# Fourier layers and pixel MLP: one stream of 32 columns in the mode mixing, channels inside in the transform along h, two buffers in the MLP

## What was changed

In mixing, the 32 columns of a mode are streamed once. In the transform along h, the moving operand is read with the channel inside (neighbouring columns are neighbouring words) and the mode outside, where before the mode was inside; the copy behind it reads PSUM in the new order. In the MLP, the first hidden layer has two SBUF buffers where it had one, one buffer of the second hidden layer moves into a tile that is free at the time, and the first matmul's wait for ScalarE is taken for each pair of images by itself.

```diff
-        REPEAT = 2
-        H1 = SQ[:, 0:4, :]
-        H2 = [RS[:, 0:2, :], RS[:, 2:4, :]]
+        H1 = [SR[:, 0:4, :], SR[:, 4:8, :]]
+        H2 = [SR[:, 8:10, :], YT0[:, :, :, :].rearrange("p y b x -> p (y b x)")[:, 2048:3072].rearrange("p (a n) -> p a n", n=CHUNK)]
...
-                                frm = U[side][rows, img, :, k0:k0 + 2 * HALF_KY - 1:2]
+                                frm = U[side][rows, img, :, k0:k0 + 2 * HALF_KY - 1:2].rearrange("p c k -> p k c")
...
-                                result = PS[to, bank, at:at + 2 * OCT * REPEAT].rearrange("p (r s b) -> p r s b", s=2, b=OCT)
-                                images = MB[:, ky, :, kx:kx + 17:16].rearrange("p b s -> p s b").unsqueeze(1).broadcast_to([P, REPEAT, 2, OCT])
+                                result = PS[to, bank, at:at + 2 * OCT].rearrange("p (s b) -> p s b", b=OCT)
+                                images = MB[:, ky, :, kx:kx + 17:16].rearrange("p b s -> p s b")
...
-                        if i >= 1:
-                            pe.wait_ge(fc1_act, 2 * (b + i))
                         for im in range(TILE_IMG):
+                            if i >= 1 and im % 2 == 0:
+                                pe.wait_ge(fc1_act, 2 * (b + i) - 1 + im // 2)
...
-                                mm = pe.matmul(PS[64 * s:64 * s + 64, 4 + pair, :], q("fc2"), H1[:, 2 * pair + s, :], start=True, stop=True)
+                                mm = pe.matmul(PS[64 * s:64 * s + 64, 4 + pair, :], q("fc2"), H1[k % 2][:, 2 * pair + s, :], start=True, stop=True)
...
-                            if i >= 1:
-                                act.wait_ge(fc2_mm, 2 * (b + i - 1) + pair + 1)
-                            act.activation(H1[:, 2 * pair:2 * pair + 2, :], PS[:, 2 * pair:2 * pair + 2, :], ACT.Gelu, bias=q("fc1b")).then_inc(fc1_act, 1)
+                            if i >= 2:
+                                act.wait_ge(fc2_mm, 2 * (b + i - 2) + pair + 1)
+                            act.activation(H1[i % 2][:, 2 * pair:2 * pair + 2, :], PS[:, 2 * pair:2 * pair + 2, :], ACT.Gelu, bias=q("fc1b")).then_inc(fc1_act, 1)
...
-                                frm = PS[:, BANKS[half][2 * pair + g], 0:2 * HALF_KY * CH].rearrange("p (b c k) -> p b k c", b=2, c=CH)
+                                frm = PS[:, BANKS[half][2 * pair + g], 0:2 * HALF_KY * CH].rearrange("p (b k c) -> p b k c", b=2, c=CH)
```

## The computation

```python
for i in range(LAYERS):                       # 4 layers, 12 modes along w, 12 + 12 along h
    x_ft = rfft2(h)
    out_ft[:, :, :M1, :M2] = einsum('bixy,ioxy->boxy', x_ft[:, :, :M1, :M2], w1)
    out_ft[:, :, -M1:, :M2] = einsum('bixy,ioxy->boxy', x_ft[:, :, -M1:, :M2], w2)
    h = irfft2(out_ft) + einsum('bchw,oc->bohw', h, conv_w[i]) + conv_b[i]
    h = layer_norm(h)
    if i < LAYERS - 1:
        h = gelu(h)
h = gelu(h @ fc1_w + fc1_b)                   # per pixel: 32 -> 128
h = gelu(h @ fc2_w + fc2_b)                   # 128 -> 64
h = h @ fc3_w + fc3_b                         # 64 -> 1
```

## Where the time went without the edit

| | us |
|---|---|
| median of 3 runs | 6293.59 |
| lowest and highest | 6276.37, 6297.55 |
| profiled execution | 6281.86 |
| its span | 6280.1 |
| PE busy (matmuls) | 5188.4 (83%) |
| PEld busy (weight loads) | 3082.8 (49%) |
| VectorE busy | 3442.5 (55%) |
| ScalarE busy | 3491.3 (56%) |

### Its profile

The page is one execution under the profiler, slowest core; times in us unless marked ns, Lnnn a source line. Parts: engine busy times, 40 slices in busy tenths (PEclk is TensorE's granted clock), DMA queues, the critical chain, the costliest instruction groups (busy, mean ns, idle before and its releaser), DMA issues. The chain is left out here.

```text
span 6280.1 us, 120647 instructions
## 1 busy us (share of the span) xinstructions
PE 5188.4 (83%) x48958; PEld 3082.8 (49%) x48958; DVE 3442.5 (55%) x4681; ACT 3491.3 (56%) x5936; POOL 136.6 (2%) x21
## 2 busy tenths in 40 slices
PE   1888897788997789997689988499999995678576
PEld 0576671466772367773277773133333332256222
DVE  7666756777666776666866666500000003576655
ACT  2555657456646566446665547466666664345343
POOL 0000000100000000000000000000000000000000
PEclk9999999899999899999899999799999998899799
DMA  2000010000001100001000001100000000030000
GB/s 98 31 31 1 31 52 36 31 5 27 31 1 56 38 25 31 31 1 56 32 31 31 31 1 55 36 1 2 1 1 1 1 1 1 1 33 4 1 1 16
DMA packets 46368, 140.98 MB, mean 22 GB/s; under 512 B 38033, under 2 KB 40273, under 8 KB 41041
## 3 DMA queue, kind: packets, MB, share of 16 engines
q1 hardware_dynamic: 45840, 133.08, 6.0%
HBM read 127.36 MB, written 6.98 MB: 21 GB/s over the span
## 5 line engine op out<-in xcount | busy, mean ns | idle before, releaser
L1083 ACT ACTIVATE E<-att_ps 128x512 f32<-128x512 f32 x1278 | 750.3, 593 | 376.6 <-PE att_ps L1034 376.4
L514 PE MATMUL PS<-Z,conv_now 128*128 128x128 f32 x4096 | 805.3, 278 | 12.3 <-DVE Z L639 12.3
L515 PE MATMUL PS<-tab,ZW 96*128 96x128 f32 x4096 | 804.0, 278 | 0.0
L388 PE MATMUL PS<-SR,tab 128*128 128x512 f32 x1280 | 703.6, 636 | 118.9 <-ACT SR L576 89.9
L514 PEld LDWEIGHTS PS<-Z,conv_now 128*128 128x128 f32 x4096 | 667.0, 194 | 253.0 <-issue 218.4
L1034 PE MATMUL att_ps<-queries,XP 64*64 64x512 f32 x5112 | 723.6, 597 | 34.5 <-issue 32.2
L1046 PE MATMUL att_ps<-E,XB 64*64 64x512 f32 x5112 | 720.6, 605 | 18.7 <-ACT E L1083 11.7
L639 DVE SCALAR_TENSOR_TENSOR Z<-PS,vecs_now,SR 128x512 f32<-128x512 f32 x640 | 478.5, 748 | 412.7 <-ACT SR L580 412.7
L515 PEld LDWEIGHTS PS<-tab,ZW 96*128 96x128 f32 x4096 | 632.9, 194 | 0.0
L576 ACT ACTIVATE SR<-PS,vecs_now 128x512 f32<-128x512 f32 x640 | 435.7, 682 | 215.7 <-PE PS L515 192.0
L1098 DVE COPY sums_feature<-att_ps 128x512 f32<-128x512 f32 x18 | 12.4, 691 | 937.3 <-PE att_ps L1046 937.3
(11 more groups left out here) (248 smaller groups left out, 7291.2 us busy)
## 6 DMA issues: line engine op xcount, KB each, us to landing
WS<-in_spec SPq DMA_DIRECT2D x16, 4608.0 KB, 14.6
ZW<-in_pix SPq DMA_DIRECT2D x20, 2048.0 KB, 14.9
tpr<-in_tokprm SPq DMA_DIRECT2D x1, 2939.0 KB, 9.5
att<-XP SPq DMA_DIRECT2D x9, 256.0 KB, 4.0
mha_v<-att SPq DMA_DIRECT2D x8, 288.0 KB, 9.1
result<-H SPq DMA_DIRECT2D x1, 2240.0 KB, 12.0
hid<-in_txt SPq DMA_DIRECT2D x4, 308.0 KB, 3.9
hid<-Z SPq DMA_DIRECT2D x64, 16.0 KB
```

The costliest lines, as they stand in the source:

```text
L388: pe.matmul(PS[:, YB + v % VB, :], t("mean"), SQ[:, v % YB, :], start=True, stop=True).then_inc(var_done, 1)
L514: pe.matmul(block, conv[:, :], pixels(ZT, c)[:, HBLK * k:HBLK * k + HBLK, :], start=True, stop=False)
L515: mm = pe.matmul(block, TT[0:HBLK * KRI, g, 4 * j + k, :], table, start=False, stop=True)
L1083: act.activation(E[:, j % 4, :], ps[:, j % 4, :], ACT.Exp, accum_out=SUM[:, j, bass.ds(n, 1)]).then_inc(weighed, 1)
```

## Expected

TensorE was taken to bound the mode transforms, and a loop of ScalarE, TensorE and VectorE the pixel MLP. Savings of 105 + 8 + 70 = 183 us from 6294 gave about 6110; predicted 6115 us, range 6030 to 6220.

## On the chip

New time over old: 0.9367, so faster.

The changed kernel takes 5895.44 us (median of 4 runs, 5891.4 to 5900.01), the kernel before 6295.57 us in the same comparison: a ratio of 0.9367, 95% interval 0.9341 to 0.9392, about 400 us less. The profiled execution took 5900.01 us, its span is 5898.2 us.

What follows compares the result with a forecast made beforehand.

Steps and rivals of the forecast that it cites:

- 105 us along h: Transform along h: reading neighbouring words instead of columns 512 B apart saves about 6.5 us per layer, 105 us over 16 layers.
- 8 us in mixing: Mixing: halving the streamed columns brings little, 0.5 us per layer, 8 us in all.
- 70 us in the MLP: Pixel MLP: two first-layer buffers let matmuls run ahead, cutting ScalarE's wait by 17 us per octet, about 70 us.
- the step that failed: Mixing: weight loads busy 17.37 us without a gap, 60 ns each, were taken as the loads' own pace.
- The floor of 113 ns: Transform along h: contiguous streaming needs about 80 ns a pass, but weight loads at 113 ns each are the next limit.
- 11 us per octet to the first eight chunks: MLP: about 11 us saved in the first eight chunks, only about 6 us later, where VectorE is busy 5.67 of 6 us.
- The rival: Mixing and inverse transform: granted clock falls to 0.50, costing 400 us, about 6510 us; given little, slower overall 0.10.

## Looking back

### Why the prediction was wrong

The time was forecast at 6115 us, by 105 us along h, 8 us in mixing and 70 us in the MLP, and came out at 5895.44 us, 400 us below the kernel before. The direction was right; the sum was 217 us too small, and nearly all of that is two of its terms, mixing first.

**The main cause of the outcome** is that TensorE streams far fewer columns whose words lie far apart in SBUF: in mixing half as many, along h none. These two stages, in which it has no gap, fell from 341.2 and 299.1 us to 178.8 and 147.1 us, 314 of the 400 us; most of the rest is ScalarE's wait in the MLP.

**Mixing (8 us forecast, 157 us measured): the step that failed.** The prediction saw the weight loads busy for 17.37 us without a gap and took the 60 ns of one for the loads' own pace, so that fewer columns could bring almost nothing. With the repetition of the columns taken out alone, the same 288 loads took half the time, and the kernel 6139.24 us where it had taken 6295.97 us. A row of loads without gaps is no bound: one load is recorded for 159 ns and the next began after 61 ns, so the records overlap; with neighbouring words a load is recorded for 138 ns and the next began after 30 ns, again without a gap. What bound the stage was the streaming of 64 columns that lie 256 B apart: with 64 neighbouring words in their place (products of other data, run once for the timing) it took 8.62 us in every layer, in place of 17.62 to 19.75 us. The number was to be had from the kernel before: along h, 192 columns of distant words took 167 ns a pass, the passes alternating between two halves of the array, or 0.87 ns a column; 64 such columns make 56 ns, close to the 61 ns that mixing showed. The prediction had seen the distant words along h and didn't look for them in mixing.

**Along h (105 us forecast, 169 us measured): right mechanism, floor too high.** That words 512 B apart stream at half the pace of neighbours was right: with their order changed alone, at the same number of columns, the kernel took 6126.86 us where it had taken 6295.97 us, and a pass 85 ns, close to the 80 ns that the prediction had for the stream. The floor of 113 ns set on it was the mis-sized term: it came from loads of 128 x 128 into the whole array (with it, 128 passes of 167 less 113 ns make 6.9 us per layer, 110 us, and not quite the 6.5 and 105 us of the forecast), while along h the loads of 64 rows alternate between two halves of it, and these followed each other every 85 ns.

The Trainium skill, TensorEngine Tiling (Array Packing), section "Key Properties", says that different tiles of the array can load weights and multiply in parallel. The trace fits this: 85 ns between loads that alternate between tiles, against 113 ns between loads into the whole array; no run here changes the alternation alone.

The Trainium skill, Advanced Engine Details and Errata, section "Memory Cachelines", says that accesses to SBUF which go to another 16-byte line each time are slower than those that stay on one. The trace agrees in kind: words 256 or 512 B apart took about twice the time of neighbours, 17.62 against 8.62 us in the first layer's mixing and 21.36 against 10.87 us along h.

**MLP (70 us forecast, 76 us measured): right size, in part by luck.** With the MLP's buffers and waits changed alone, the kernel took 6224.49 us where it had taken 6300.31 us. As forecast, ScalarE's wait ahead of its first GELU, mostly for the second layer's matmuls, went: 190.9 us before and 20.5 us after. In part it moved: the second GELU now waits 63.9 us for the last layer's matmuls. The forecast gave 11 us per octet to the first eight chunks and only 6 us to the other 24, with no row for either, because there VectorE would have no room and its output copies would hold TensorE back. That was wrong: in the first octet of the changed kernel the last layer's matmuls of two chunks followed those of the two before after 7.46 or 7.47 us (904.18 to 911.64) at every pair but the last, with VectorE splitting pixels or not, where in the kernel before it was 8.87 us (947.91 to 956.78) at nearly every pair. At 1.4 us a pair that is about 6 us for the first eight chunks and 17 us for the rest, so the two errors nearly cancel. With this part changed alone the loads of the last layer waited 3.2 us for the output copies in all four octets, and VectorE's splitting of pixels held up only the end: TensorE stood 4.21 us there before the next octet, where it had stood 3.12 us. The prediction took VectorE's room from one window of 6 us, 5.67 us of it busy; over 30 us (1010 to 1040) it was busy 26.18 us, so it had more room.

**The rival** was a fall of the granted clock in mixing and the inverse transform behind it for want of streamed columns, to about 6510 us. It didn't come: the clock is 1.00 in mixing and in the stages behind it.

Changed each alone, the three parts gave 157, 169 and 76 us, 402 us together, and the whole change 400 us, so they hardly touch each other.

### What to carry to other kernels

Before pricing a matmul stage, work out how far apart in SBUF the words of neighbouring columns lie, in every stage and not only in the one that the change reorders, and compare the time of a column with a stage that streams neighbours. Don't read weight loads without gaps as a bound, since their records can overlap (159 ns each, one every 61 ns, here): compare their pace with that of the same load elsewhere, at the same place and shape in the array, and check the stream first. Read the headroom of an engine over several turns of the loop, not over one short window.

### What the runs showed of the hardware

Distant words cost about a factor of two in streaming, at 256 B as at 512 B (8.62 to 17.62 us in mixing, where the lower figure is a floor, so that the factor may be larger, and 10.87 to 21.36 us along h). The time of distant words also varied from layer to layer, 17.62 to 19.75 us in mixing at a granted clock of 1.00, while neighbouring words took 8.62 us in all 16 layers; why it varied stays open.

For 288 passes with 64-column weights that alternate between two halves of the array, the stage doesn't go below 8.6 us, 30 ns a pass, with 64 neighbouring columns or with 32; what sets this floor stays open. VectorE's transposes out of PSUM took 558 ns reading words 24 B apart and 557 ns reading neighbours: the order that halved TensorE's time along h made no difference to them.
